# Moving key loads, two turns, key ropes and low parts by a few slots in the first batches of an attention and mixture kernel

### What does this kernel compute?

```python
# grouped attention: 16 query heads, 4 key heads of width 32, causal
q, k = rope(rms_norm(layernorm(x))), rope(rms_norm(ctx))
attn = softmax(where(causal, q @ k.T / sqrt(32), -1e30))
x = x + (attn @ v) @ w_out.T
# mixture: router with top 4 of 128, 8 basis units mixed per token, a shared pair of units
xt = layernorm(x)
basis = silu(xt @ w_gate) * (xt @ w_up)
x = x + mixed(basis, top4(softmax(xt @ w_router))) @ w_down + shared(xt)
```

### What does the change do?

Tables (a number is a slot counted from the batch's first; the place in a tuple is the tile, in `stack` a tuple of slots for the tile's loads):

```diff
 FIRST_TILES = dict(
-    rope=(-34, -32, -20, -12, -7, 6, 8, 14, 19, 24), turn=(-17, -13, -8, -1, 6, 12, 15, 21, 27, 34),
-    stack=((), (), (), (), (7, 7, 7, 13), (17, 19), (16, 18, 18, 19), (22,) * 4, (28,) * 4, (35,) * 4))
+    rope=(-34, -32, -20, -12, -7, 6, 8, 14, 19, 24), turn=(-17, -13, -8, -1, 6, 12, 15, 21, 29, 31),
+    stack=((), (), (), (), (7, 7, 7, 13), (17, 29), (16, 18, 18, 19), (22,) * 4, (30,) * 4, (35,) * 4))
 SECOND_TILES = dict(
-    rope=(-18, -15, -12, -9, -5, -2, 0, 7, 12, 17), turn=(-15, -12, -6, -5, -1, 4, 8, 12, 17, 21),
+    rope=(-21, -17, -13, -9, -5, -2, 0, 7, 12, 17), turn=(-16, -12, -6, -5, -1, 4, 8, 12, 17, 21),
...
-MOMENTS = (-39, -38, 4, 5, -32, -27, -13, -9)
+MOMENTS = (-39, -38, 4, 5, -33, -27, -13, -9)
...
+                for u in attended_before(s - 2):
+                    if u < KV - 1:
+                        out_low(u)
                 for u in attended_before(s):
-                    out_low(u)
+                    if u >= KV - 1:
+                        out_low(u)
```

### What does the profiler show before the change?

The page is one execution under the profiler, slowest core; times in us unless marked ns, Lnnn a source line. Parts: engine busy times, 40 slices in busy tenths (PEclk is TensorE's granted clock), DMA queues, the critical chain, the costliest instruction groups (busy, mean ns, idle before and its releaser), DMA issues. The chain is left out here.

```text
span 814.6 us, 15292 instructions
## 1 busy us (share of the span) xinstructions
PE 769.1 (94%) x4180; PEld 611.8 (75%) x4180; DVE 645.7 (79%) x1635; ACT 577.5 (71%) x1413; POOL 531.0 (65%) x685
## 2 busy tenths in 40 slices
PE   3677799999999999999999999999999999999998
PEld 2555677777778878777778778777778887788876
DVE  7766787889888787889798787898788787688774
ACT  3877887787777767778788767787778775654542
POOL 5574679875597759775677849776565525652561
PEclk9978799999999999999999999999999999999999
DMA  8322145454545546645455445554545345445550
GB/s 299 114 74 82 31 132 170 146 178 153 164 164 174 171 139 203 208 147 182 146 172 178 139 157 184 165 164 147 188 166 174 106 142 194 156 156 163 197 184 27
DMA packets 57052, 127.03 MB, mean 156 GB/s; under 512 B 10920, under 2 KB 28040, under 8 KB 56968
## 3 DMA queue, kind: packets, MB, share of 16 engines
q1 hardware_dynamic: 56968, 126.04, 47.1%
HBM read 107.55 MB, written 4.46 MB: 138 GB/s over the span
## 5 line engine op out<-in xcount | busy, mean ns | idle before, releaser
L1624 PE MATMUL u<-w_h,t_h 128*128 128x512 f32 x640 | 258.2, 403 | 3.4 <-issue 2.7
L1624 PE MATMUL u<-w_l,t_h 128*128 128x512 f32 x640 | 250.6, 392 | 0.0
L1624 PE MATMUL u<-w_h,t_l 128*128 128x512 f32 x640 | 250.4, 391 | 0.0
L1277 DVE TENSOR_TENSOR w_l<-w_raw,w_h 128x512 fp32r<-128x512 f32 x288 | 242.7, 870 | 0.5 <-ACT w_h L942 0.5
L942 ACT ACTIVATE w_h<-w_raw 128x512 fp32r<-128x512 f32 x384 | 219.0, 621 | 10.1 <-DMA w_raw<-in_w_units 10.1
L900 POOL TENSOR_TENSOR w_l<-w_raw,w_h 128x512 fp32r<-128x512 f32 x96 | 138.4, 1442 | 101.6 <-ACT w_h L942 101.4
L976 ACT ACTIVATE scores<-scores,mx 128x384 f32<-128x384 f32 (+1 forms) x224 | 128.8, 575 | 74.3 <-DVE mx L1220 72.7
L908 POOL TENSOR_TENSOR macc<-macc,gb 128x256 f32<-128x256 f32 x112 | 106.2, 951 | 63.3 <-DVE gb L1380 62.8
L1220 DVE CUSTOM_DVE_ANT_0 scores<-s,mask_qk 128x384 f32<-128x384 f32 (+1 forms) x224 | 112.3, 503 | 42.7 <-PE s L1500 41.9
L1624 PEld LDWEIGHTS u<-w_h,t_h 128*128 128x128 f32 x640 | 120.6, 188 | 29.8 <-issue 6.7
L1624 PEld LDWEIGHTS u<-w_h,t_l 128*128 128x128 f32 x640 | 120.2, 188 | 27.0
(11 more groups left out here) (152 smaller groups left out, 1184.5 us busy)
## 6 DMA issues: line engine op xcount, KB each, us to landing
w_raw<-in_w_units SPq DMA_DIRECT2D x160, 512.0 KB, 4.3
w_raw<-in_w_out_t SPq DMA_DIRECT2D x16, 512.0 KB, 5.0
w_raw<-in_shared_w_down SPq DMA_DIRECT2D x16, 512.0 KB, 4.6
q_st<-turned_h SPq DMA_DIRECT2D x224, 32.0 KB, 2.8
out<-x SPq DMA_DIRECT2D x16, 256.0 KB, 2.3
q_st<-turned_l SPq DMA_DIRECT2D x112, 32.0 KB, 2.7
x<-in_x SPq DMA_DIRECT2D x3, 1024.0 KB, 9.5
k_st<-turned_h SPq DMA_DIRECT2D x48, 32.0 KB, 2.8
```

Source lines behind the costliest of these rows:

```text
L1277: e.tensor_tensor(w_l[:, i % WR, k, :], w_raw[:, i % WR, k, :], f32(w_h[:, i % WR, k, :]), ALU.subtract).then_inc(s_wl, 1)
L1624: last = e.matmul(u_bank[n % 2][:], t[:, k, cols], ww[:, i % WR, k, :], start=(k == 0 and m == 0), stop=(k == KC - 1 and m == 2))
```

### How fast was the old version?

| | |
|---|---|
| time, median of 3 runs | 816.74 us (815.09 to 817.26) |
| profiled execution: time, span | 816.34 us, 814.6 us |
| TensorE matmul busy | 769.1 us, 94% |
| VectorE busy | 645.7 us, 79% |
| ScalarE busy | 577.5 us, 71% |
| GpSimd busy | 531.0 us, 65% |
| mean granted clock of TensorE | 0.983 of full speed |

### Did it help?

Change in run time: -0.35%.

The changed kernel takes 813.2 us (median of 10 runs, 811.64 to 815.93), the kernel before 816.66 us (median of its 10 runs, 814.0 to 817.29). The ratio is 0.9965, 95% interval 0.9953 to 0.9977: 2.9 us less, 1.9 to 3.8. The profiled execution took 812.86 us, with a span of 811.1 us.

What follows compares the result with a forecast made beforehand. TensorE, busy nearly without a break from about 125 us, was taken as the bound, so only reaching that sooner counts. Terms of 1.6 + 1.6 = 3.2 us took 816.7 to 813.5 us, 80% range 811.0 to 816.8.

Steps and rivals of the forecast that it cites:

- the first term: TensorE's 3.05 us wait for the rows of maxima: key loads moved behind them save 1.6 us, counted in full.
- What bounds the kernel: From about 125 us TensorE is busy 94% of the span; only what brings it there sooner counts.
- The queue: DMA queue before the rows: three key loads issued at 50.27 us hold it about 1.6 us, delaying the rows as much.
- The second term: Around 80 us: sooner key rope and turn save 1.6 us, about half of TensorE's 3.22 us waits for GpSimd and VectorE.
- The other moves, given nothing,: Outputs' low parts, ninth and tenth turns, moments a slot sooner: only shift work on engines with idle time; 0 us.
- The way to the other side: Before the first projection: moved work between ScalarE's and GpSimd's splits starts it later, with colder clock; 819.5 us, slower 0.09.

### Why was the prediction right in its time, and off in one term?

The main cause of the 2.9 us (ratio 0.9965) is the move of three key loads behind the rows of maxima in SyncE's DMA queue. Three pairs of kernels differ in that move alone: on the kernel before it takes off 1.6 us (0.6 to 2.7), on the kernel with the sooner ropes 1.8 us (2.0 against 0.2), and taken out of the whole change it gives back 2.2 us (2.9 against 0.7). The mean is 1.9 us of the 2.9. Of the two moves that were measured by themselves, this one and the sooner ropes and key turn, it is the only one clear of zero. The rest, about 1 us, belongs to the other moves together and is not settled among them. The shares are no finer than that: taking the sooner ropes, key turn and moments out of the whole change cost as much as taking out the key loads (2.1 us), and what was left, with the key loads still moved, measured 0.8 us, less than the key loads by themselves.

A rival cause, that the changed kernel merely spends less time at the lower clock, is not borne out. Over all runs with a recorded clock the mean granted clock of TensorE is 0.9828 in the changed kernel (10 runs) and 0.9843 and 0.9832 in the kernel before (35 runs on one chip, 23 on another). With only the key loads moved it is 0.9858 against 0.9843, and with the sooner ropes in addition 0.9863 against 0.9832. Among runs of the same kernel 0.001 more of clock goes with some 0.16 us less (an estimate, fitted to all these runs), so the clock may account for 0.2 of the 1.6 us and for 0.5 of the 2.0.

The prediction was 813.5 us, and 813.2 was measured. That the two lie 0.3 us apart is in part luck: the first term came out somewhat above its 1.6 us and the second, with a mean of 0.9 us, below.

- **What bounds the kernel.** It said that only what brings TensorE sooner to its busy stretch counts. So it is in the main: from 130 to 780 us TensorE is busy 646.1 of 650 us before and 646.2 after, and of the 3.5 us by which the two profiled spans differ 2.9 are made by 147 us.
- **The queue.** It said that the key loads at 50.27 us hold the queue 1.6 us, and that the rows, ready at 59.70, would leave 1.6 us sooner. With that move alone they left at 60.86 instead of 62.38, 1.5 us sooner, in an execution whose queue ran 0.85 us behind; in the whole change at 60.23, 2.15 us sooner. That is more than the 1.6 us: the last load ahead of the rows took 1.11 us in the kernel before and the rows left 0.53 us behind it, in the changed kernel 0.59 and 0.12 us. The queue had been issuing with gaps of 0.1 us from 33 to 61.85 us, at 0.5 to 0.6 us for a load of 32 or 64 KB, so a load not needed until slot 34 was paid for by all behind it. When the key loads alone were put back into the changed kernel, TensorE waited 1.91 us for the last query head of the span instead of for the rows. The Trainium skill (DMA: Bandwidth & Descriptors, "Issuing engines are not separate DMA queues") says that issuing on several engines saves only the sequencer's time to initiate, "usually small relative to the DMA itself". Here it is not small: the two DMAs of the rows take 1.29 us to issue, and TensorE had them 2.45 us after the start of their issue (62.38 to 64.83).
- **The size of the first term.** It was given as 1.6 us and measured 1.6 to 2.2. But the prediction left 1.1 to 1.5 us of the wait standing, and nothing of it stood. TensorE was slower to get there: in the profiled executions of the changed kernel and of the one with the key loads alone its clock was at the lower level (1.2 GHz) from 59 us, before the second pass, and the two query turns now stand ahead of it too. The second pass thus began only 0.32 us sooner in the changed kernel, while the projection behind it ran at 2.4 GHz from 66 us, where before it ran at 1.2 GHz until 71; the lead at its end was 1.9 us. The sum of the prediction did not count the clock. Whether the removed wait moved it is not shown: with the key loads alone moved the wait was gone too, and the clock stayed low until 69 us.
- **The second term, 1.6 us for the sooner key rope and turn,** is the step that was mis-sized, or at least not borne out (about half of the 3.22 us of waits was counted). Alone this move measured 0.2 us (1.1 less to 0.7 more), on top of the key loads 0.4 us (2.0 against 1.6), and 2.1 us when taken out of the whole change (2.9 against 0.8), each of the two differences good to about 1.3 us. The mean is 0.9 us. The mechanism was right as far as it went: the 1.25 us wait for GpSimd and the 1.97 us for the bank are gone, and with the turn alone put back at 37 the transpose waits 3.38 us for VectorE. What the prediction named as the limit, the bank that VectorE frees behind the split, took the place of both: 2.39 us at the first routing product. The lead of 4.3 us there had shrunk to 2.1 us by 101 us, the clock being low for 13.7 us after and for 10.2 before.
- **The other moves, given nothing,** (query turns at 29 and 31, low parts later) measure -0.8, 0.5 and 0.9 us in three pairs, each good to about 1.3 us: nothing that can be told from zero, as the prediction had it. In the trace they fill TensorE's wait for the rows.
- **The way to the other side,** a later first projection by way of ScalarE and GpSimd, did not come: the projection started 0.37 us sooner (65.80 against 66.17). Its cause was near, though: with the loads and ropes moved but the low parts and turns left, the projection waited 0.98 us for a low part on GpSimd.

Left open: how the last 1 us is shared between the key turn and the others, whether the moves help each other more than their single measurements add up to, and how often the clock falls at which place. The query turns and the low parts were not moved by themselves. The profiled executions of these kernels had low stretches at different places in the first 100 us, and one execution of each does not tell a habit from chance.

### What carries over to other kernels?

Read a DMA queue as an engine: where it issues without gaps, the order in which loads are issued is a schedule, and a load issued long before its reader (here slot 19 for slot 34) delays whatever small and urgent one stands behind it. When a wait is caused by a bank that comes round by rotation, moving an unrelated short product by one slot can shift the wait off it, but only as far as the next product that needs a bank from the busy engine (here 1.97 us gone at the transpose, 2.39 us at the routing product).

### What did the runs show of the hardware?

The granted clock in the first 105 us takes two levels, 0.50 and 1.00 (a window of 1 us with a value between them holds a change), and the low stretches that began after 56 us were 3.4, 6.8, 10.2 or 13.7 us long: 6.8 and 10.2 us before, 6.8 and 13.7 after, 10.2 and 6.8 with the key loads alone, 6.8, 3.4 and 3.4 with the ropes alone. Of these four the last had the least low clock (13.6 us in sum, 17.0 before) and was not measurably faster than the kernel before, and the changed kernel had the most (20.5) and was the fastest. With key loads and ropes moved it was 6.8 us in all, at a gain of 2.0 us, so a single trace's clock is a poor guide to a median. Single runs of one kernel spread over 4 us (811.64 to 815.93), more than the whole effect under study.
